# Retention scores of the third and fourth row group issued as one interleaved pair, and expert pieces placed anew

### What is the reference?

```python
def _retention(x, Wq, Wk, Wv, Wg, Wo, gn_s, gn_b, Dm, cos, sin):
    Q = (x @ Wq).reshape(B, S, H, DH)          # H = 8 heads of DH = 16
    K = (x @ Wk).reshape(B, S, H, DH)
    V = (x @ Wv).reshape(B, S, H, DH)
    Q = _rotate(Q, cos, sin)
    K = _rotate(K, cos, -sin)
    att = jnp.einsum('bnhd,bmhd->bhnm', Q, K) * Dm
    Y = jnp.einsum('bhnm,bmhd->bnhd', att, V)
    ...                                        # normalise per head
    G = jax.nn.swish(x @ Wg)
    return G * Y @ Wo

for i in range(L):                             # L = 4
    Yr = _retention(_layer_norm(X, ...), ...) + X
    X = jax.nn.gelu(_layer_norm(Yr, ...) @ W1[i]) @ W2[i] + Yr

for e in range(E):                             # the experts, E = 8, on the same input
    g = xf @ wg[e].T
    u = xf @ wu[e].T
    y = jax.nn.silu(g) * u @ w_down[e].T
    out = out + comb[:, e:e + 1] * y
```

### Which lines change?

On TensorE, `scores` no longer issues one row group (its two tiles `k` one after the other) but a pair of row groups, with the groups alternating inside each `k`. The third and fourth group are now issued together where the third stood. They wait for both masks of the first pair. The fourth no longer follows `retain(m, 0)`. VectorE's order is as it was. The first pair, which was adjacent already, now alternates as well. The plans are laid anew.

```diff
-LATE_AT = [-2, -2, 0, 1, 2, 5, 9, 12, 13, 16, 19, 22]
+LATE_AT = [-2, -2, 0, 1, 3, 7, 9, 13, 11, 15, 19, 24]
...
-                def scores(m, r):
+                def scores(m, pair):
...
-                    if r == 0:
+                    if pair == 0:
                         pe.wait_ge(qk_copied.sem, qk_copied.at(it, m + 1))
                         pe.wait_ge(state_ready.sem, state_ready.at(it, m + 1))
-                    if r >= 2:
-                        pe.wait_ge(att_ready.sem, att_ready.at(it, m * NR + r - 1))
-                    dst = B_bank[b] if r % 2 == 0 else bank[7]
-                    rows = slice(32 * r, 32 * r + 32)
+                    else:
+                        pe.wait_ge(att_ready.sem, att_ready.at(it, m * NR + 2))
                     for k in range(2):
-                        last = mm(dst[:, k * T:(k + 1) * T], Kh[rows, (2 * b + k) * P:(2 * b + k + 1) * P],
-                                  Qm[rows, b, k].rearrange("p j t -> p (j t)"), start=True, stop=True)
-                    last.then_inc(att_ps.sem, 1)
+                        for r in (2 * pair, 2 * pair + 1):
+                            dst = B_bank[b] if r % 2 == 0 else bank[7]
+                            rows = slice(32 * r, 32 * r + 32)
+                            done = mm(dst[:, k * T:(k + 1) * T], Kh[rows, (2 * b + k) * P:(2 * b + k + 1) * P],
+                                      Qm[rows, b, k].rearrange("p j t -> p (j t)"), start=True, stop=True)
+                            if k == 1:
+                                done.then_inc(att_ps.sem, 1)
...
-                    if here:
-                        scores(m, 1)
                     if h == 0:
                         turn_input(1)
...
                     if here:
-                        scores(m, 2)
+                        scores(m, 1)
                     fill(h, 7)
                     if here:
                         retain(m, 0)
                     if h == 0:
                         gate_logits()
-                    if here:
-                        scores(m, 3)
                     fill(h, 8)
```

Of `PLAN_NEXT` and `PLAN_LAST` (9 half steps of 12 slots each) half steps 1 and 3 to 8 of the first and 1 to 6 of the second change, by one or two pieces in a slot; the pieces themselves stay. An example, half step 4 of each plan:

```diff
 PLAN_NEXT
-    0, 0, 2, 0, 0, 0, 1, 1, 1, 3, 2, 0,
+    0, 0, 2, 0, 0, 0, 1, 0, 0, 3, 3, 1,
 PLAN_LAST
-    1, 0, 3, 0, 0, 0, 0, 0, 1, 0, 1, 2,
+    1, 0, 2, 0, 0, 0, 0, 0, 1, 0, 1, 2,
```

### Where does the old version spend its time?

The page is one execution under the profiler, slowest core; times in us unless marked ns, Lnnn a source line. Parts: engine busy times, 40 slices in busy tenths (PEclk is TensorE's granted clock), DMA queues, the critical chain, the costliest instruction groups (busy, mean ns, idle before and its releaser), DMA issues.

```text
span 561.7 us, 8426 instructions; the slowest of 8 cores (553.1 to 561.7 us)
## 1 busy us (share of the span) xinstructions
PE 475.4 (85%) x3200; PEld 356.6 (63%) x3200; DVE 308.4 (55%) x872; ACT 230.6 (41%) x435; POOL 162.2 (29%) x197
## 2 busy tenths in 40 slices
PE   2699889779997889989797988878888779889895
PEld 2586656557865566777575665656666657657674
DVE  3347822556675464666545781355635635557554
ACT  2348364214424434355346435431433424443522
POOL 4109510132332131321334411012321323223230
PEclk9999999768999999899899999986869958999989
DMA  7960000000000000000000000000000000000000
GB/s 225 346 208 1 1 1 1 2 1 1 1 1 1 1 1 1 1 1 1 2 0 17 3 1 2 1 1 1 1 0 1 2 0 1 2 1 2 0 1 19
DMA packets 3735, 11.97 MB, mean 21 GB/s; under 512 B 240, under 2 KB 2544, under 8 KB 3440
## 3 DMA queue, kind: packets, MB, share of 16 engines
q1 hardware_dynamic: 3696, 11.45, 6.3%
HBM read 10.92 MB, written 0.52 MB: 20 GB/s over the span
## 4 chain that ended last, share of the span: by engine, by line
PE 61%; DVE 18%; ACT 9%; POOL 4%; issue 4%; DMA 2%; SPq 1%; DVEq 0%; POOLq 0%
PE bank L604 14%; PE bank L914 7%; PE bank L871 5%; PE bank L595 4%; PE bank L927 3%; PE bank L596 3%; PE bank L597 3%; DVE Pr L1723 3%; DVE xh L1486 3%; PE bank L965 2%; PE bank L930 2%; DVE st L1477 2%; POOL ln_r L1359 2%; PE bank L724 2%; ACT Pr L1162 2%
## 5 line engine op out<-in xcount | busy, mean ns | idle before, releaser
L1356 POOL TENSOR_TENSOR ln_v<-mv,s_start 128x2 f32<-128x2 f32 x36 | 7.1, 196 | 257.8 <-DVE mv L1481 257.8
L604 PE MATMUL bank<-s_ffn,hf 128*128 128x128 f32 x544 | 75.2, 283 | 6.5 <-DVE x L1556 3.0
L604 PEld LDWEIGHTS bank<-s_ffn,hf 128*128 128x128 f32 x544 | 70.4, 196 | 14.8 <-issue 9.6
L1420 POOL TENSOR_TENSOR rr<-rv,s_start 128x8 f32<-128x8 f32 x32 | 51.7, 1636 | 55.7 <-DVE rv L1734 55.7
L914 PE MATMUL bank<-Km 32*128 32x256 f32 x256 | 58.0, 417 | 5.0 <-DVE Pr L1723 1.9
L1723 DVE TENSOR_TENSOR Pr<-bank,s_attn 128x512 f32<-128x512 f32 x64 | 42.3, 681 | 33.3 <-PE bank L914 33.3
L1184 ACT ACTIVATE Km<-bank,s_attn 128x256 f32<-128x256 f32 x32 | 18.1, 564 | 78.6 <-PE bank L591 78.5
L914 PEld LDWEIGHTS bank<-Km 32*128 32x128 f32 x256 | 34.4, 192 | 15.8 <-DVE Pr L1723 4.6
L1162 ACT ACTIVATE Pr<-bank 128x384 f32<-128x384 f32 x64 | 28.6, 496 | 37.7 <-PE bank L807 37.7
L871 PE MATMUL bank<-s_attn,Km 128*128 128x256 f32 x128 | 37.0, 440 | 5.9 <-ACT Km L1184 5.9
L604 PE MATMUL bank<-s_attn,Km 128*128 128x128 f32 x192 | 30.8, 300 | 6.0 <-ACT Km L1245 6.0
(11 more groups left out here) (162 smaller groups left out, 1015.3 us busy)
## 6 DMA issues: line engine op xcount, KB each, us to landing
s_attn<-w_attn SPq DMA_DIRECT2D x1, 3402.0 KB, 20.5
s_ffn<-w_ffn SPq DMA_DIRECT2D x1, 2944.0 KB, 29.0
s_ffn<-w_ffn SPq DMA_DIRECT2D x2, 768.0 KB, 10.2
s_attn<-w_attn SPq DMA_DIRECT2D x1, 583.5 KB, 10.0
s_late<-w_late SPq DMA_DIRECT2D x1, 528.0 KB, 21.6
x_in<-x SPq DMA_DIRECT2D x2, 256.0 KB, 9.3
s_ffn<-w_ffn SPq DMA_DIRECT2D x2, 256.0 KB, 7.4
out<-X SPq DMA_DIRECT2D x2, 256.0 KB, 2.4
```

Source lines behind the costliest of these rows:

```text
L604: last = mm(dst[:, col + i * P:col + (i + 1) * P], lhs[j][:, k * P:(k + 1) * P], rhs_blocks[j], start=(j == 0), stop=(j == n - 1))
L1420: G.tensor_tensor(rr[:, b, heads], rv[:, b, heads], W["minus_half"][:, 0:H1], ALU.pow).then_inc(var_root.sem, 1)
```

### How fast was the old version?

| What | Value |
|---|---|
| Time, median of 3 runs (lowest to highest) | 563.06 us (562.86 to 566.93) |
| Profiled execution: its time | 564.21 us |
| Profiled execution: span of its slowest core | 561.7 us |
| Spans of the 8 cores | 553.1 to 561.7 us |
| TensorE matmul busy (PE) | 475.4 us, 85% of the span |
| VectorE busy (DVE) | 308.4 us, 55% |
| ScalarE busy (ACT) | 230.6 us, 41% |
| GpSimd busy (POOL) | 162.2 us, 29% |
| Chain that ended last, by engine | PE 61%, DVE 18%, ACT 9%, POOL 4%, issue 4% |
| Score products (line 914): 256 instructions | 58.0 us busy, 7% of the chain |

### What was predicted before the run?

TensorE was taken to set the pace in most half layers of the second block, leaving the chain to VectorE around the layer norm. Of 16.6 us saved, 55% counted, first block nothing: 563.1 - 9.1 = 554 us, range 546 to 561.

### What happened to the run time?

Change in run time: -3.7%.

| | Before | After |
|---|---|---|
| Time, median (lowest to highest) | 563.61 us (562.62 to 567.22, and one of 626.39) | 543.49 us (542.20 to 545.47) |
| Ratio, 95% interval | | 0.9631 (0.9604 to 0.9657) |
| Span of the slowest core, profiled execution | 561.7 us | 542.9 us |
| TensorE busy on that core | 475.4 us | 448.8 us |
| Busy time of the scores' products | 58.0 us | 37.5 us |

The kernel became 20 us faster.

A forecast was written before the change was run, and what follows sets the result against it.

The forecast's parts named there:

- Together the third and fourth group should take about 1.07 us instead of 1.05 and 1.06 us, 16.6 us in all: Second block's score products: issuing both groups together saves some 1.04 us of TensorE time per half layer, over 16 half layers.
- Alternation inside the pair brings nothing: First pair of score products: alternating should bring nothing that counts, as the pair already takes no longer than one group.
- Not all of the 16.6 us reaches the end: Second block's layer norm: TensorE, earlier by 1.04 us, waits there instead unless expert pieces fill the gap; 55% counted.
- TensorE's 15 waits for normalised rows, 16.2 us: Layer norm waits before the change: with 32 such turns in two passes, read as about half the half layers bound.
- My deduction: Part of the 16.6 us of TensorE time taken as lost to layer norm waits: 7.5 us.
- The size I gave, 9.1 us: Whole kernel: forecast gain, counted as 55% of 16.6 us, taken off 563.1 us.
- The new plan gives part of it back, and nothing for the first block: Re-laid pieces move towards the layer norm gaps and recover part of the loss, inside the 55%; first block counted nothing.
- The strongest way to the other side: Third group waits one mask later (0.66 us); if no piece covers it, 16 half layers return 10.6 us, giving 565 us.

### Why the prediction missed: right cause, no term for the plans

The kernel went from 563.6 to 543.5 us (ratio 0.963, interval 0.960 to 0.966). I had predicted 554 us, range 546 to 561. The direction was right, the size was half of the measured one. What failed is the step that gave the three plans no gain of their own: alone they bring 9 us.

**The main cause** is that the score products of the third and the fourth row group, once adjacent, run at the same time, because they use different rows of the array. With both groups of this pair put on the same 32 rows, and every instruction, wait and place as in the changed kernel, the time was 563.2 us, ratio 0.995 instead of 0.963. The pair took 1.99 us instead of 1.13 us in the timeline (1.92 instead of 1.06 us in the chain of waits), and the scores' busy time over the span was 55.4 us instead of 37.5 us (58.0 us in the kernel before). The loss of 3.2% holds more than TensorE's own time: with the same rows the cores also spent 80.4 us at the lower clock instead of 49.0 us, and at 0.22 to 0.36 us of span for each such us that would be 7 to 11 us, an estimate from the spread between the cores. Against kernels that keep the four separate groups the whole pair is worth about 2%, and the plans the rest. The Trainium skill, "TensorE: Matmul & The Clock Gate", section "The mechanism" of its part on packing small matmuls, says that tiles at different row groups overlap in the array; by that rule, the trace agrees, with eight instructions in 1.06 us on different rows.

- **Together the third and fourth group should take about 1.07 us instead of 1.05 and 1.06 us, 16.6 us in all.** The 1.06 us in the chain of waits are as forecast. The sum was too small: the scores' busy time fell by 20.5 us. A part of that is work at the lower clock, which my rows did not hold: an instruction of that line takes 374 ns in the median and up to 791 ns.
- **Alternation inside the pair brings nothing.** Right: with each row group's two tiles issued one after the other the kernel took 544.6 us, ratio 0.961, and the scores 37.8 us.
- **Not all of the 16.6 us reaches the end, because the layer norm ends the wait.** The mechanism was right, its reading was not. I took TensorE's 15 waits for normalised rows, 16.2 us, for a sign that half of the half layers were bound there already. Only 4 of them, 1.1 us, stood beside the fourth mask; the others belong to layer norms that the pair does not touch. With the pair and the old plans the waits beside the fourth mask were 7.1 us, in the changed kernel 9.1 us, so the pair made them. My deduction was 7.5 us and the pair alone added 6.0 us of them; since it was worked out from waits that have little to do with them, that is luck. The size I gave, 9.1 us, was to hold the help of the plans as well; the pair with the old plans alone already brought 11 to 13 us (552.4 and 554.7 us beside 565.4 us).
- **The new plan gives part of it back, and nothing for the first block.** This is the step that failed. I let the plans only fill gaps that the pair opened, at no term of their own. The three plans alone, with the scores of before, took 556.2 us beside 565.4 us, ratio 0.982 (0.979 to 0.986); the mean span of the cores fell by 6 us, the rest is a slowest core nearer the mean. The first block's plan, which I set to zero, gave 3.4 us: the two first blocks went from 58.4 and 59.0 us to 57.0 and 57.0 us, and back to 58.6 and 58.8 us when only this plan was undone. In the first block of pass one it took away 1.3 of 1.7 us of TensorE's waits for VectorE.
- **A thing the sum left out: the clock.** I priced all work as at 2.4 GHz. A core spent (1 - clock) x 2 x span at 1.2 GHz, which is 61.9 us before and 49.0 us after (mean over cores and executions). At 0.31 us of span for each such us, as the spread between the cores of the kernel before has it, that is about 4 us, an estimate from rows. It lies inside the gains of the pair and of the plans and does not come on top of them. It also went the other way: with the second pair on the same rows it was 80.4 us, and TensorE's busy time rose by 26.4 us over the changed kernel's (475.2 against 448.8 us), of which 17.9 us are the scores'. How much of the loss there went by way of the clock no run shows.
- **The strongest way to the other side**, the wait for the second mask: it came, at a size of 5.3 us over the span (from 1.9 to 7.2 us) instead of 10.6 us, and the early place is worth more than it costs. With the pair placed later, behind the first retention product, this wait was gone, but VectorE got its scores later (its idle time before the masks 43.8 us instead of 22.1 us), and the kernel took 550.8 us, 1.1% more than the 544.6 us at the early place, both beside the same kernel before. The plans were kept, and part of this can be theirs.

A sum by ratios, each part against the state before it: the new plans -1.8% (0.9824); the pair brought together but kept from overlapping +1.3% (0.9948 against 0.9824); the overlap -3.2% (0.9631 against 0.9948). The +1.3% comes with a longer wait for the second mask (1.9 to 7.5 us) and with more time at the lower clock; the two were not measured apart. The pair as a whole is thus -2.0% on top of the plans. In the other order it is nearly the same: the pair alone about -2.1% (two times only), the plans on top of it -1.6%. So the two parts add up, and their shares hardly depend on the order. A split of the plans' effect in the second blocks, slot by slot, was not tried.

What stays open: why the time at the lower clock fell. It changed with every variant (48.3 to 80.4 us), and was lowest in the changed kernel and in the same kernel without alternation, but no run changed the clock alone. So the 4 us are argued from the spread between cores, not shown by a run.

### What carries over to other kernels?

Here two products of 32 rows each on different row groups took the time of one when nothing stood between them (1.06 us for eight instructions, 1.05 us for four). Look for such products that a dependency or an old habit has kept apart, and check that the early place is kept, as the engine behind them waits otherwise. Price the re-laid schedule as a term of its own: a diff that moves filler pieces can give nearly as much as the operation it accompanies (1.8% beside 2.0% here), in stages that the operation never touches. Before a wait is taken for the one that will bind, sort its occurrences by place: here 15.1 of 16.2 us stood where the change does not reach. Read the granted clock by core before pricing, since the time at the lower level moved with every variant of the same work.

### What did the runs show of the hardware that was not expected?

- In-order issue of both tiles of one row group ahead of the other row group's costs nothing against alternation: 37.8 us of scores without, 37.5 us with it. In the trace of the kernel without alternation the two groups' first products start at 201.155 and 201.169 us, 0.014 us apart, and the later ones follow in such twos.
- The same 256 instructions, with one group of the second pair moved onto the rows of the other, left the cores at the lower clock for 80.4 us instead of 49.0 us, in executions of one kernel that agreed within 0.3% (562.55 to 564.26 us).
- The cores of one execution spread by up to 9 us, and the longer ones are those with the lower granted clock: 534.1 us at 0.968 and 542.9 us at 0.947 after.
